# Attention operands as two float32r parts instead of three bfloat16 parts, every layer's heads on two 64-row tiles

### What does this kernel compute?

```python
x = x + ssm(layernorm(x)); x = x + ffn(layernorm(x))
x = x + local(layernorm(x)); x = x + ffn(layernorm(x))      # local: 32 heads of 8 dims, 8 key heads, plus a memory term
x = x + latent(layernorm(x))                                # latent: 16 heads of 16 dims
x = x + modulated(layernorm(x))                             # 16 heads of 16 dims, causal
x = x + shared(layernorm(x))                                # 16 heads of 16 dims, one key head
x = x + modulated(layernorm(x))
def attention(q, k, v):
    scores = einsum('bqhd,bkhd->bhqk', q, k) * scale        # (causal mask in the modulated layers)
    return einsum('bhqk,bkhd->bqhd', softmax(scores), v)
```

### What was edited?

Keys, queries and peaks are split into two float32r parts (a float32r product takes float32 words as operands). The 6 terms become 3 (4 in the local layer), so a head of 16 dims takes 48 rows, and the heads of all layers lie in pairs on rows 0 and 64. Products of a pair follow each other on the two row tiles: a row stage now takes one query tile of two heads instead of two query tiles of one. The second split (ScalarE) and the third (VectorE) fall away, and so do two of GpSimd's three operations on the peaks and one of the three peak transfers. In the masked layers the mask products of the scores come ahead of the head products, and those of the rows behind both. The stacks hold 4 bytes a value in place of 2, with half the rows; the number and size of the transfers of the 16-dim layers stay (six of 128 KB for each half's keys or queries), the local ones go from twelve to eight. A few small tensors move to other places.

```diff
-STACK = 96
-
-TERMS = [(0, 0), (0, 1), (0, 2), (1, 0), (1, 1), (2, 0)]
+
+TERMS = [(0, 0), (0, 1), (1, 0)]
+TERMS8 = [(0, 0), (0, 1), (1, 0), (1, 1)]
...
-POOL_LEVELS = (0, 1)
+POOL_LEVELS = (0,)
...
+def side_by_side(m):
+
+    return [(m - m % 2, m % 2), (m - m % 2 + 1, m % 2)]
+
+
 def row_items(m):
 
-    if MIXED[ORDER[m][0]] != "local":
-        return [(m, t) for t in row_tiles(m)]
-    return [(m - m % 2, m % 2), (m - m % 2 + 1, m % 2)]
-
-
-def slot(l, c):
-
-    return c % 2 * 2 + c // 2 if MIXED[l] == "local" else c
-
-
-def early_tiles(m):
-
-    return range(1) if own_first(m) else range(HT)
+    return [(m, t) for t in row_tiles(m)] if own_first(m) else side_by_side(m)
+
+
+def early_items(m):
+
+    return [(m, 0)] if own_first(m) else side_by_side(m)
+
+
+def slot(c, heads=4):
+
+    return c % 2 * (heads // 2) + c // 2
 
...
-        q_alone = [q[:, 0:2048].bitcast(BF16).rearrange("p (h t) -> p h t", h=HEADS) for q in q_flat]
-        k_flat = [stacks[:, 2 + i, :] for i in range(2)]
-        k_stack = [k.bitcast(BF16).rearrange("p (h t) -> p h t", h=HEADS) for k in k_flat]
-        q_last = q_flat[0][:, 0:2048].bitcast(BF16).rearrange("p (t h q) -> p t h q", t=HT, h=HEADS)
+        q_stack = [view_at(f"q_stack{s}", [P, HEADS, H], F32R, offset=stacks_base + 16384 * s)
+                   for s in range(HALVES)]
+        k_stack = [view_at(f"k_stack{i}", [P, HEADS // 2, T], F32R, offset=stacks_base + 16384 * (2 + i))
+                   for i in range(2)]
+        q_last = q_stack[0][:, 0:HEADS // 2, :].rearrange("p h q -> p (h q)").rearrange("p (t h q) -> p t h q", t=HT, h=HEADS // 2)
...
-        rest = sb("rest", [P, 2, T])
-        part = sb("part", [P, 4, 3, T], BF16)
+        rest = sb("rest", [P, T])
+        part_base = next_base()
+        part = sb("part", [P, 4, 2, T], F32R)
...
+        def terms_of(kind):
+            return TERMS8 if kind == "local" else TERMS
+
         def term_rows(kind):
-            return 8 * len(TERMS) if kind == "local" else STACK
+            return 8 * len(TERMS8) if kind == "local" else 16 * len(TERMS)
 
         def rows_of_head(kind, h, more=0):
 
-            a = SIDE * (h % 2) if kind == "local" else 0
-            return slice(a, a + term_rows(kind) + more)
-
-        def queries_of(l, s, g, h, more=0):
-
-            i = HEADS // 2 * g + h // 2 if MIXED[l] == "local" else h
-            return q_alone[s][rows_of_head(MIXED[l], h, more), i, :]
-
-        def keys_of_head(l, h, cols, more=0):
-
-            i = head_of_keys(MIXED[l], h)
-            return keys_of(l)[rows_of_head(MIXED[l], h, more), i // 2 if MIXED[l] == "local" else i, cols]
+            return slice(SIDE * (h % 2), SIDE * (h % 2) + term_rows(kind) + more)
 
         def query(m, t):
 
             l, s, g, h = ORDER[m]
             if l == LAST:
-                return q_last[0:STACK, t, h, :]
-            return queries_of(l, s, g, h)[:, t * P:t * P + P]
+                return q_last[rows_of_head(MIXED[l], h), t, h // 2, :]
+            return q_stack[s][rows_of_head(MIXED[l], h), HEADS // 2 * g + h // 2, t * P:t * P + P]
+
+        def queries_from(l, s, g, h, q0):
+
+            rows = rows_of_head(MIXED[l], h, 2)
+            if l == LAST:
+                return q_last[rows, q0 // P:, h // 2, :]
+            return q_stack[s][rows, HEADS // 2 * g + h // 2, q0:]
+
+        def keys_of_head(l, h, cols, more=0):
+
+            return keys_of(l)[rows_of_head(MIXED[l], h, more), head_of_keys(MIXED[l], h) // 2, cols]
...
             kind, n = MIXED[l], part_of(s, what)
             if level:
-                engine.wait_ge(*(second_part if level == 1 else part_ready).at((l, s, what)))
+                engine.wait_ge(*low_at(l, s, what))
             elif kind == "shared":
                 engine.wait_ge(*first_part.at((l, s, what)))
             elif elu_input(l, what):
                 engine.wait_ge(*ring("projection", l, s, what).act.at(("proj", l, s, what)))
             else:
                 engine.wait_ge(*first_part_act.at((l, s, what)))
-            if kind == "local" and what == "k":
+            if what == "k":
                 engine.wait_ge(*ones_ready.at((l, s)))
-            for r, term in enumerate(TERMS):
+            w = 8 if kind == "local" else 16
+            sig = pool_stacked if on_pool(s, what, level) else stacked[s][what]
+            for r, term in enumerate(terms_of(kind)):
                 if term[what == "k"] != level:
                     continue
-                sig = pool_stacked if on_pool(s, what, level) else stacked[s][what]
-                if kind == "local":
-                    for side in range(2):
-                        rows = slice(SIDE * side + 8 * r, SIDE * side + 8 * r + 8)
-                        if what == "k":
-                            dst, src = keys_of(l)[rows, 0:4, tokens(s)], part[side:64:2, n, level, 0:H]
-                        else:
-                            dst, src = q_alone[s][rows, :, :], part[:, n, level, side * H:side * H + H]
-                        engine.dma_start(dst, src).then_inc(*sig.next(l, 16))
-                    continue
-                rows = slice(r * 16, (r + 1) * 16)
-                src = part[0:rows_in(l, what), n, level, 0:columns_in(l, what)]
-                if what == "k" and kind == "shared":
-                    dst = keys_of(l)[rows, 0:8, tokens(s)]
-                elif what == "k":
+                for side in range(2):
+                    rows = slice(SIDE * side + w * r, SIDE * side + w * r + w)
                     dst = keys_of(l)[rows, :, tokens(s)]
-                elif l == LAST:
-                    dst = q_last[rows, s, :, :]
-                else:
-                    dst = q_alone[s][rows, :, :]
-                engine.dma_start(dst, src).then_inc(*sig.next(l, 16))
+                    if what == "k" and kind == "local":
+                        dst, src = keys_of(l)[rows, 0:4, tokens(s)], part[side:64:2, n, level, 0:H]
+                    elif what == "k" and kind == "shared":
+                        dst, src = keys_of(l)[rows, 0, tokens(s)], part[0:P:8, n, level, 0:H]
+                    elif what == "k":
+                        src = part[:, n, level, side * H:side * H + H]
+                    elif l == LAST:
+                        dst, src = q_last[rows, s, :, :], part[:, n, level, side * P:side * P + P]
+                    else:
+                        dst = q_stack[s][rows, :, :] if kind == "local" else q_stack[s][rows, 0:HEADS // 2, :]
+                        src = part[:, n, level, side * H:side * H + H]
+                    engine.dma_start(dst.bitcast(F32), src.bitcast(F32)).then_inc(*sig.next(l, 16))
 
...
-                def row_scores(m, t):
+                def row_scores(m):
 
                     l, s, g, h = ORDER[m]
-                    kind = MIXED[l]
-                    if t == 0 and h == 0:
+                    if h == 0:
                         for s2 in range(HALVES if l != 5 else s + 1):
                             wait_stacked(pe, l, s2, "k")
                         wait_stacked(pe, l, s, "q")
-                    if l == LAST and t == HT - 1 and h == 0:
+                    if l == LAST and h == 0:
                         wait_stacked(pe, l, 1, "k")
                         wait_stacked(pe, l, 1, "q")
-                    b = ring("rows", m, t)
-                    k0, keys = H if split(m) and l != LAST else 0, last_key(l, s, t)
-                    b.wait_free(pe)
-                    last = nc.tensor.matmul(b.t[:, 0:keys - k0], query(m, t), keys_of_head(l, h, slice(k0, keys)),
-                                            start=True, stop=kind != "modulated")
-                    if l == 5:
-                        last = nc.tensor.matmul(b.t[:, keys - P:keys], ident_b[:, :], causal[:, 0, :],
-                                                start=False, stop=True)
-                    if l == LAST:
-                        last = nc.tensor.matmul(b.t[:, keys - 2 * P:keys], ident_b[:, :],
-                                                own_mask[:, 0, :, :].rearrange("p u k -> p (u k)"), start=False, stop=True)
-                    last.then_inc(*b.fill(("rows", m, t), "dve"))
+                    masked = l in (5, LAST)
+                    for m2, t in row_items(m):
+                        b = ring("rows", m2, t)
+                        k0, keys = H if split(m) and l != LAST else 0, last_key(l, s, t)
+                        b.wait_free(pe)
+                        last = nc.tensor.matmul(b.t[:, 0:keys - k0], query(m2, t), keys_of_head(l, ORDER[m2][3], slice(k0, keys)),
+                                                start=True, stop=not masked)
+                        if not masked:
+                            last.then_inc(*b.fill(("rows", m2, t), "dve"))
+                    if not masked:
+                        return
+                    for m2, t in row_items(m):
```

(94 more changed lines are left out.)

105 lines of the change are left out of this document (51 added, 54 removed).

### What does the profiler show before the change?

One profiled execution on the slowest core, in us unless ns is written; L12 is line 12 of the kernel. 1 busy time (PEld: TensorE's weight loads), 2 busy tenths in 40 slices (PEclk: granted clock), 3 DMA queues, 4 the chain that ended last, 5 costly groups with the idle time before them and its releaser, 6 DMA issues.

```text
span 701.2 us, 10776 instructions; the slowest of 8 cores (689.9 to 701.2 us)
## 1 busy us (share of the span) xinstructions
PE 622.7 (89%) x4003; PEld 362.7 (52%) x4003; DVE 410.5 (59%) x883; ACT 281.4 (40%) x462; POOL 139.5 (20%) x232
## 2 busy tenths in 40 slices
PE   7989998798989899769999689999986999886988
PEld 4346886223323288533444458744774344462567
DVE  2676546898989244458872533382545887555222
ACT  1752122175858721213766042027110277720620
POOL 4602002212761200111121111021001111221100
PEclk8899999689989999956999589979998599987998
DMA  8930004022000000760218005000302100063000
GB/s 234 260 132 0 1 6 55 9 48 68 11 2 3 2 1 0 91 83 9 62 33 92 1 2 75 16 2 2 61 8 55 14 2 2 1 98 40 2 1 15
DMA packets 29091, 28.04 MB, mean 40 GB/s; under 512 B 8296, under 2 KB 25640, under 8 KB 28400
## 3 DMA queue, kind: packets, MB, share of 16 engines
q1 hardware_dynamic: 27840, 24.90, 19.0%
q0 software_dynamic: 1200, 2.46, 2.1%
HBM read 13.84 MB, written 0.26 MB: 20 GB/s over the span
## 4 chain that ended last, share of the span: by engine, by line
PE 67%; DVE 19%; ACT 4%; issue 4%; DMA 3%; POOL 2%; SPq 1%; DVEq 0%; ACTq 0%; POOLq 0%
DVE peaks L1423 11%; PE score L813 11%; PE row L813 9%; PE pv L1030 9%; PE score L1006 8%; PE score L1090 7%; PE row L944 6%; PE row L1109 6%; PE row L1041 2%; PE row L822 1%; ACT probs L1670 1%; DMA stacks<-part 1%; ACT oT L1692 1%; DVE early_peaks L1436 1%; PE score L1201 1%
## 5 line engine op out<-in xcount | busy, mean ns | idle before, releaser
L1423 DVE TENSOR_REDUCE peaks<-row 128x1 f32<-128x512 f32 (+3 forms) x336 | 190.4, 621 | 36.6 <-PE row L944 16.7
L1670 ACT ACTIVATE probs<-score 128x1024 f32<-128x1024 f32 (+1 forms) x168 | 164.8, 984 | 75.8 <-PE score L1006 52.0
L944 PE MATMUL row<-stacks 48*128 48x512 bf16 (+4 forms) x336 | 115.0, 428 | 19.2 <-DVE peaks L1423 11.0
L1030 PE MATMUL pv<-probs,values 128*17 128x256 f32 (+1 forms) x1344 | 105.0, 385 | 8.2 <-ACT oT L1692 5.1
L1006 PE MATMUL score<-stacks 99*128 99x256 bf16 (+2 forms) x672 | 97.9, 283 | 3.0 <-DMA stacks<-peak_part 2.6
L1006 PEld LDWEIGHTS score<-stacks 99*128 99x128 bf16 (+1 forms) x672 | 46.1, 100 | 60.1 <-issue 50.6
L944 PEld LDWEIGHTS row<-stacks 96*128 96x128 bf16 (+1 forms) x336 | 32.9, 105 | 63.2 <-DVE peaks L1423 44.1
L1835 POOL TENSOR_TENSOR peak_rest<-peak_rest,peak_part 8x128 f32<-8x128 f32 (+1 forms) x44 | 18.4, 419 | 228.3 <-ACT peak_rest L1684 228.0
L813 PE MATMUL score<-nT,wide 128*128 128x256 f32 x240 | 59.3, 393 | 4.2 <-DVE exact L1328 2.6
L1835 POOL TENSOR_TENSOR rstd<-veps,minus_half 128x1 f32<-128x1 f32 (+2 forms) x22 | 15.9, 723 | 207.8 <-DVE veps L1264 207.1
L1482 DVE SCALAR_TENSOR_TENSOR silu_g<-silu_g,score 128x512 f32<-128x512 f32 x28 | 19.3, 688 | 60.7 <-ACT silu_g L1704 30.6
(11 more groups left out here) (201 smaller groups left out, 795.2 us busy)
## 6 DMA issues: line engine op xcount, KB each, us to landing
stacks<-part SPq DMA_DIRECT2D x57, 128.0 KB
stacks<-part SPq DMA_DIRECT2D x43, 64.0 KB
stacks<-in_ff_ug SPq DMA_DIRECT2D x1, 2048.0 KB, 13.3
stacks<-peak_part SPq DMA_DIRECT2D x120, 2.0 KB
stacks<-part POOLq DMA_DIRECT2D x15, 128.0 KB, 4.8
stacks<-in_ff_down SPq DMA_DIRECT2D x1, 1024.0 KB, 9.1
wide<-in_mod_in SPq DMA_DIRECT2D x1, 1024.0 KB, 7.7
wide<-in_mod_up SPq DMA_DIRECT2D x1, 1024.0 KB, 10.2
```

The lines of the kernel that those rows point to most:

```text
L944: last = nc.tensor.matmul(b.t[:, 0:keys - k0], query(m, t), keys_of_head(l, h, slice(k0, keys)), start=True, stop=kind != "modulated")
L1030: last = nc.tensor.matmul(b.t[32 * c:32 * c + VW, q0:H], values_at(l)[:, kt, hk, :], probs[:, n % 2, slot(l, c), q0:], start=kt == 0, stop ...
L1423: ins = nc.vector.tensor_reduce(peak_of(m, t), b.t[:, 0:keys], AX.X, ALU.max, negate=True)
L1670: nc.scalar.activation(probs[:, n % 2, :, q0:], b.t[:, :, :].rearrange("p a (b t) -> p (a b) t", b=2)[:, :, q0:], ACT.Exp, scale=(8.0 if M ...
```

### What were the times without the change?

| | before |
|---|---|
| time, median of 2 runs | 704.87 us (703.58 to 706.16) |
| the profiled execution | 703.03 us, span of its slowest core (core 1) 701.2 us |
| spans of the cores | 689.9 to 701.2 us, mean granted clock 0.886 to 0.908 |
| TensorE matmul busy | 622.7 us (89%), 4003 instructions |
| VectorE, ScalarE, GpSimd busy | 410.5, 281.4, 139.5 us |
| chain that ended last | PE 67%, DVE 19%, ACT 4%, issue 4%, DMA 3% |
| row products L944, x336 | 115.0 us busy |
| score products L1006, x672 | 97.9 us busy |
| peaks L1423, x336 | 190.4 us busy, 621 ns each |
| second part L1636 (ACT), third part L1363 (DVE), x20 each | 565 and 608 ns each |
| local attention, 139 to 208 us | VectorE busy 62.95 of 69 us, TensorE 61.22 |
| latent attention, 323 to 398 us | TensorE busy 67.09 of 75 us, VectorE 46.09 |
| shared attention, 550 to 606 us | TensorE busy 55.16 of 56 us, VectorE 44.30 |
| four scores, two rows on the chain at 557 us, clock at half | 0.85 us each group |
| eight float32 records of 256 columns on the chain at 678 us | 1.73 us |

### Faster or slower?

The kernel now needs 10.5% more time.

The changed kernel takes 786.19 us, median of 11 runs (773.85 to 817.42), against 704.98 us for the kernel before (10 runs, 701.99 to 708.33). The ratio is 1.105, with a 95% interval of 1.099 to 1.111: slower by 10%, far outside the predicted 667 to 702 us. In some executions of any kernel the four cores of one half of the chip run at a lower granted clock and take a few per cent longer: the ratios 1.105, 1.064 and 1.123 leave such executions out, and beside the first four experiments, where all seven executions of the kernel before were of this kind, the ratio is that of the median of the four cores that were left alone (695.5 us for the kernel before, 771.9 us for the changed kernel, which makes 1.110).

What follows compares the result with a forecast made beforehand. The prediction took TensorE to bound the latent and shared attention and VectorE the local one. Gains of about 10, 6 and 5 us made 705 - 21 = 684 us, range 667 to 702.

Steps and rivals of the forecast that it cites:

- The step of the latent and shared attention: Latent and shared attention: head pairs on two row tiles bring steps near 1.42 us, about 10 us over 64 steps.
- float32r streams in one pass: Products of the parts: a float32r product adds about 0.11 us, one pass, as a bfloat16 one does.
- The local attention: Local attention: VectorE is the bound, busy 63 of 69 us, 1.24 us a step; nothing to be had.
- The half clock: Some ten steps at half clock and the masked layers, last layer included: about 6 us gained.
- The shorter split: Ahead of the last transfers: a copy and a subtraction of 0.6 us each fall away; 5 us at five layer starts.
- The other side: Local attention: float32r weight loads do not overlap, steps reach 1.35 us or more, lower granted clock; 720 us, slower at 0.07.

Runs made afterwards that it cites:

- the first four experiments: The changed kernel with bfloat16 parts; 48 and 50 local rows; both edits; bursts of full products: 1.003, 1.071, 0.992 and 1.081 of the kernel before.

### Why was the prediction wrong?

The main cause of the 10% is the clock of TensorE in the local attention. There the changed kernel runs products of 32 and 34 rows in float32r, and on a median core 124 of 158 us pass at half clock (a granted clock of 0.50), against 25 of 116 us before. That stretch alone is 42 of the 75 us that the median stretches of a core grew by. A step takes 2.43 us at half clock and 1.42 at full; some 42 of the 64 local steps ran at half on seven cores, all on the eighth, against 2 to 6 before. By steps this is some 38 x 1.01 = 38 us for the clock and 64 x 0.17 = 11 us for the longer step at full clock, together 49 us against the 42 measured. Two runs show the clock from both sides. With bursts of full products (128 rows by 128 columns) put between the local steps, pure additional work of 12 to 15 us, the half clock there fell from 124 to 51 us, the stretch from 158 to 145 us, and the kernel from 1.110 to 1.081 of the time before. With one useless added term, 40 rows in place of 32, the half clock fell to 52 us, the stretch to 124 us, and the kernel from 1.105 to 1.064.

Point by point:

- **The step of the latent and shared attention.** Forecast: from 1.53 us to about 1.42, by pairs on two row tiles. Right, and too cautious: 1.28 and 1.34 us at full clock. That four scores of 50 rows take 0.34 us and two rows 0.33 also bears out that float32r streams in one pass. Yet the two stretches ended at +2.3 and -2.2 us, since their time at half clock rose from 31 to 43 and from 22 to 27 us, and VectorE's 1.29 us for two peaks stands close behind such a step.
- **The local attention.** Forecast: VectorE is the bound, nothing to be had, so the layer stood in the sum at zero. This is the step that failed: the layer lost 42 us. "Nothing to be had" was read as "nothing to be lost". The change took the rows there from 48 to 32 and doubled the weight load from about 95 to 182 ns, and TensorE had no slack for it: it was already busy 61.22 of 69 us. The step at full clock became bound by TensorE, 1.42 us in place of 1.25, about 11 us over 64 steps, and then the clock stayed down, which cost the rest.
- **The half clock.** Forecast: 6 us gained, as shorter groups save twice as much at half clock. The sign was wrong. A step at half clock did get shorter in the layers of 16 dims, from 3.00 us (two steps in the trace before) to 2.14 us. But the forecast took the time at half clock as given, and it depends on what the products do: from 117 to 145 us a core it went to 300 to 388. With bfloat16 in place of float32r, all else as changed, it was 169 to 215 us and the kernel took 707.83 us, 1.003 of the time before.
- **The shorter split.** Forecast: 5 us. It cannot be told apart; the share of transfers in the chain fell from 3% to 1%, and no stretch shows the gain.
- **The other side.** The prediction named a way to lose, with a time of 720 us: weight loads that do not overlap, local steps of 1.35 us or more, a lower granted clock. The loads of a pair do overlap (0.003 us apart); the other two came true. It was priced with the step at full clock and had 0.07 for its chance; a local attention wholly at half clock, 2.43 us a step in place of 1.25, is 64 x 1.18 = 76 us more.

Why did the step not lift the clock? That it did not is plain: in the changed kernel the clock rose within the local attention only behind the full products of its memory term, and having fallen there it stayed down for 72 to 75 us on seven of eight cores; with 40 and 42 rows it came back by itself after 3.4 us on six. Two things behind it are shown, one is not. Shown: the dtype counts by its weight loads or by something that goes with them (bfloat16 alone took the local stretch from 158 to 122 us; it also halves the bytes of the transfers, but these hold only 1% of the chain, some 8 us). Shown: products of 32 rows that alternate with products of 34 lose the load ahead. The load starts with the product, in place of 0.21 us before it, and a step at half clock takes 2.43 us in place of 2.14 with 40 and 42 rows. Between 40 and 48 rows the step does not change. A step at half clock so stands longer on its loads. Both edits together, bfloat16 and 48 rows, bring the stretch back to 114 us with 23 at half clock. Neither ingredient alone keeps the clock down as long: 32 and 34 rows in bfloat16 left 53 us at half clock, and the long float32r load with 40 and 42 rows left 52 us, against 124 us for both. Not shown is what of it counts for the clock: the longer waits on loads, or the fewer rows that products of 32 and 34 fill.

The Trainium skill, in the page "TensorE: Matmul & The Clock Gate", section "Weight-path perf modes — Fast Weight Load (FWL) and DoubleRow", says that the fast load of weights is on for 128 weights of a type other than float32. In the traces bfloat16 loads in 92 ns, while float32r, though it streams like bfloat16, loads in 182 ns, like plain float32 with 186 ns. The same page, in the section "What's actually happening", says that the throttled state is the default and that activity releases it. The rises agree with that: the clock of one core came up behind 3.63 us of full products, and in the run with the bursts behind 5.85 us. Yet on another core TensorE was busy 150.96 of 151 us in the local attention and stayed at half clock.

The causal and the last layer, 16.5 and 13.1 us, have the same two ingredients. Their mask products fill 128 rows. Beside 96-row products the loads went ahead; beside 48-row ones they do not. At half clock a row of 512 columns with its mask took 0.57 us before in the causal layer; two such rows with their masks took 1.66 us on one core of the changed kernel. In the last layer, where no order was changed for the rows, it went from 0.64 to 1.05 us, and to 0.87 us with bfloat16. That the order of the masks in the causal layer was to blame is refuted: with each mask back behind its row product a row with its mask took 0.94 us and the stretch grew from 121 to 129 us. With bfloat16 it fell to 112 and the last to 62 us. No run changed the height of the products in these two layers, so what the height does to their clock is argued from the traces and the bfloat16 run.

### What carries over to other kernels?

Where TensorE is nearly full, ask of a change that makes its products cheaper whether its clock will stay up, and price the step at both levels of the clock, also in stages that it is not meant to help. Keep products that follow each other in one height of row tile: in these traces 32 rows beside 34, or 48 beside 128, cost their weight loads in full, and float32r made the load twice as long (182 ns against 92). A look at how soon the weight load starts ahead of its product shows it in one row of the trace.

### What did the hardware show that was not expected?

- Fewer rows were slower. Local steps took 2.43 us at half clock with 32 and 34 rows and 2.14 with 40 and 42 or 48 and 50, though every product streams the same columns; at full clock 1.42 against 1.35.
- A weight load goes ahead of running products on the same rows if both need the same height of tile (40 beside 42 rows: 0.21 us ahead), and not if the height changes (32 beside 34: 0; 48 beside 128: 0). That what counts is whether both fit the same tile of 32, 64 or 128 rows is inferred from these pairs of heights; no others were run. The Trainium skill, in the page "TensorE: Matmul & The Clock Gate", section "The mechanism", lets a load go ahead where its row group does not conflict or where it goes to the background weight buffer, and then lists loads as overlapping only where the row groups differ. The loads of the 40-row products went ahead while 42-row products ran on the same rows, against that list, and the measurement decides.
- A step that keeps TensorE busy need not bring the clock up: on one core the local attention held half clock for 181 us, with TensorE busy 150.96 us of a window of 151, and on the seven others the clock rose only behind full products, held for 34 to 38 us, and then stayed down for 72 to 75 us. Of one program, the core with the 181 us took 787.0 us and the fastest core 757.5.
